# A two-lane recurrent and mixture kernel: the order of the engines' work between two turns is changed

## The edit

The order of work changes on four engines; no instruction is added or removed.

1. PE: the transpositions of xn move ahead of the last two expert outputs; those of zn stay. The products run k before decay, and the second lane's values follow the tail's transpositions.
2. ACT drains k before decay, lane 1's values after the tail's rows and each lane's queries right behind its shift, and copies r's masked halves (front_r) of lane 0 before the keys and of lane 1 after them.
3. DVE divides the context of bank h (ctx_hi) of each lane first, and that of bank y (ctx_lo) of both lanes at the end.
4. DVE computes the root between the two lanes' shifts.
5. POOL computes the root's pow before rd, and starts rd only when rootT is there.

```diff
@@ -553,9 +553,11 @@
 
             both = range(LANES)
 
-            def front_turned(i, g):
+            def turned_x(i, g):
                 ready(pe, i, g, "xn")
                 transposes(i, g, "xnT", xn[g])
+
+            def turned_z(i, g):
                 ready(pe, i, g, "zn")
                 transposes(i, g, "znT", zn[g])
 
@@ -564,15 +566,14 @@
                     route(i, g)
                 for g in both:
                     drained(pe, i, g, "znT")
+                    product(i, g, "k", WT["Wk0"][:], znT[g][:])
                     product(i, g, "decay", w_decay[:], znT[g][:])
-                    product(i, g, "k", WT["Wk0"][:], znT[g][:])
                 for g in both:
                     product(i, g, "r", WT["Wr0"][:], znT[g][:])
 
-            def front_values(i):
-
-                for g in both:
-                    token_product(i, g, "v", znT[g], WT["Wv0"][:], range(TILES), P)
+            def front_values(i, g):
+
+                token_product(i, g, "v", znT[g], WT["Wv0"][:], range(TILES), P)
 
             def front_level(i):
                 for g in both:
@@ -594,13 +595,15 @@
                     if n + 1 < E:
                         for g in both:
                             expert_in(i, g, n + 1)
+                    if next_front and n + LANES >= E:
+                        turned_x(i + 1, n + LANES - E)
                     for g in both:
                         expert_out(i, g, n)
                 for g in both:
                     mix(i, g)
                 for g in both:
                     if next_front:
-                        front_turned(i + 1, g)
+                        turned_z(i + 1, g)
                     mixed(i, g)
 
             def tail_turned(i):
@@ -645,10 +648,12 @@
                     context(i, g, "ctx_hi", (2, 3))
 
             for g in both:
-                front_turned(0, g)
+                turned_x(0, g)
+                turned_z(0, g)
             pe.wait_ge(prep_done, 2)
             front_products(0)
-            front_values(0)
+            for g in both:
+                front_values(0, g)
             for g in both:
                 diag(0, g)
             pe.wait_ge(pool_set, 1)
@@ -663,8 +668,9 @@
             def turn(i):
                 main(i, True)
                 front_products(i + 1)
-                front_values(i + 1)
+                front_values(i + 1, 0)
                 tail_turned(i)
+                front_values(i + 1, 1)
                 if i == 0:
                     pe.wait_ge(qkv_set, 3)
                 tail_queries(i)
@@ -762,8 +768,8 @@
                 front_hi(i)
                 for g in both:
 
+                    drain(i, g, "k", kF[g][:], ACT.Copy)
                     drain(i, g, "decay", decay[g][:], ACT.Sigmoid, bias=neg_bw[:], scale=-1.0)
-                    drain(i, g, "k", kF[g][:], ACT.Copy)
                 for g in both:
                     drain(i, g, "r", r_sig[g][:], ACT.Sigmoid)
 
@@ -832,9 +838,8 @@
                 af(xk[g][:], now(g), ACT.Identity, bias=less_k[:], scale=WT["mu_k"][:])
                 drains(af(xr[g][:], now(g), ACT.Identity, bias=less_r[:], scale=WT["mu_r"][:]), g, "xn1T")
 
-            def tail_q(i):
-                for g in both:
-                    drain(i, g, "q", qT[g][:], ACT.Relu, bias=WT["bq"][:])
+            def tail_q(i, g):
+                drain(i, g, "q", qT[g][:], ACT.Relu, bias=WT["bq"][:])
 
             def tail_kv(i, g):
                 for m, name in enumerate((own(i, "kv_lo"), own(i, "kv_hi"))):
@@ -876,17 +881,18 @@
                 main(i, True, last_out)
                 mixed(i)
                 front_first(i + 1)
-                for g in both:
-                    front_values(i + 1, g)
+                front_values(i + 1, 0)
                 tail_rows(i)
+                front_values(i + 1, 1)
                 for g in both:
                     tail_shift(i, g)
-                tail_q(i)
+                    tail_q(i, g)
                 for g in both:
                     tail_kv(i, g)
+                front_r(i + 1, (0,))
                 for g in both:
                     tail_key(i, g)
-                    front_r(i + 1, (g,))
+                front_r(i + 1, (1,))
                 for g in both:
                     tail_ffn(i, g)
                 tail_end(i)
@@ -900,7 +906,8 @@
             for g in both:
                 tail_shift(TURNS - 1, g)
                 tail_kv(TURNS - 1, g)
-            tail_q(TURNS - 1)
+            for g in both:
+                tail_q(TURNS - 1, g)
             for g in both:
                 tail_key(TURNS - 1, g)
             for g in both:
@@ -1154,19 +1161,22 @@
                 return tiles[:, :, 0:AH * DEN].rearrange("p j (h d) -> p j h d", d=DEN)
 
             def tail_ctx(i):
-                for g in both:
-                    halves = [(name, slice(2 * m, 2 * m + 2), heads_of(name, g))
-                              for m, name in enumerate((own(i, "ctx_lo"), own(i, "ctx_hi")))]
-                    for name, js, ps in halves:
+                halves = [[(name, slice(2 * m, 2 * m + 2), heads_of(name, g))
+                           for m, name in enumerate((own(i, "ctx_lo"), own(i, "ctx_hi")))] for g in both]
+
+                def divided(g, name, js, ps):
+                    drains(tt(att[g][:, js, :].rearrange("p j (h d) -> p j h d", d=AD), ps[:, :, :, 0:AD],
+                              rden[g][:, js, :].unsqueeze(3).to_broadcast([P, 2, AH, AD]), ALU.mult), g, name)
+
+                for g in both:
+                    for name, js, ps in halves[g]:
                         full(dve, i, g, name)
                         last = ts(dmax[g][:, js, :], ps[:, :, :, AD], EPS_DENOM, None, ALU.max)
                     step(i, last)
                     step(i, nc.vector.reciprocal(rden[g][:], dmax[g][:]))
-                    for name, js, ps in halves:
-                        drains(tt(att[g][:, js, :].rearrange("p j (h d) -> p j h d", d=AD),
-                                  ps[:, :, :, 0:AD],
-                                  rden[g][:, js, :].unsqueeze(3).to_broadcast([P, 2, AH, AD]), ALU.mult),
-                               g, name)
+                    divided(g, *halves[g][1])
+                for g in both:
+                    divided(g, *halves[g][0])
 
             def tail_sum(i, g):
                 ready(dve, i, g, "ysum")
@@ -1254,9 +1264,9 @@
                 for g in both:
                     tail_xn1(i, g)
                 front_route(i + 1)
-                for g in both:
-                    tail_shift(i, g)
+                tail_shift(i, 0)
                 front_root(i + 1)
+                tail_shift(i, 1)
                 for g in both:
                     front_diag(i + 1, g)
                 tail_kvm(i)
@@ -1440,8 +1450,9 @@
                 tail_gate(i)
                 ready(pool, i, LANES - 1, "xn1")
                 front_rk(i + 1)
+                front_root(i + 1)
+                ready_both(pool, i + 1, "rootT")
                 front_r(i + 1)
-                front_root(i + 1)
                 front_lo(i + 1)
                 start(i + 1)
                 tail_gate1(i)
```

## The program it belongs to

```python
xn = layernorm(x)
s = L0_attn(xn)        # layernorm again; decay = sigmoid(z@Wx@Ww+bw), k, v, r = sigmoid(z@Wr)
                       # state = (1-decay)*state + k v^T; out = r.state, over 256 tokens; out @ Wo
g = silu(L0_ffn(xn))   # 8 experts, the top 2 of a sigmoid router, share = top / (sum of top)
x = x + s * g
xn = layernorm(x)
s = L1_attn(xn)        # linear attention, 16 heads: relu(q), relu(k), ctx/denom, + x, layernorm
g = silu(L1_ffn(xn))   # xr, xk mix x with the token before; sigmoid(xr Wr) * (relu(xk Wk)^2 Wv)
x = x + s * g
```

## Baseline

| what | value |
|---|---|
| median of 3 runs | 599.22 us (597.45 to 599.86) |
| profiled execution, its own time | 597.92 us |
| its span | 596.1 us |
| granted TensorE clock | 0.975 of full speed |
| PE busy | 531.4 us (89%) |
| DVE busy | 507.9 us (85%) |
| ACT busy | 404.4 us (68%) |
| POOL busy | 368.8 us (62%) |

### One profiled run, no edit

One profiled execution on the slowest core, in us unless ns is written; L12 is line 12 of the kernel. 1 busy time (PEld: TensorE's weight loads), 2 busy tenths in 40 slices (PEclk: granted clock), 3 DMA queues, 4 the chain that ended last, 5 costly groups with the idle time before them and its releaser, 6 DMA issues. The chain is left out here.

```text
span 596.1 us, 18167 instructions
## 1 busy us (share of the span) xinstructions
PE 531.4 (89%) x6694; PEld 428.2 (72%) x6694; DVE 507.9 (85%) x1429; ACT 404.4 (68%) x840; POOL 368.8 (62%) x376
## 2 busy tenths in 40 slices
PE   3689989999989998999989999899989999899491
PEld 2468957887678876788578876788667885788471
DVE  5887598988988899988989889989999869887757
ACT  5536786668847878569856788479775688538252
POOL 4855356656866477764876468764777637664414
PEclk9979999999999999999999999999999999999786
DMA  8064012711154020730136110640207211540101
GB/s 258 6 209 114 2 37 68 204 55 37 36 178 146 0 71 18 210 97 19 53 124 157 44 51 22 179 143 1 71 21 218 52 36 35 157 133 2 36 1 36
DMA packets 47492, 49.74 MB, mean 83 GB/s; under 512 B 5952, under 2 KB 30528, under 8 KB 47296
## 3 DMA queue, kind: packets, MB, share of 16 engines
q1 hardware_dynamic: 47424, 48.75, 28.2%
HBM read 44.27 MB, written 4.46 MB: 82 GB/s over the span
## 5 line engine op out<-in xcount | busy, mean ns | idle before, releaser
L714 ACT ACTIVATE act_sq<-u 128x512 f32<-128x512 f32 x128 | 76.1, 624 | 106.0 <-DVE u L984 79.8
L500 PEld LDWEIGHTS bank_y<-late,act_sq 128*128 128x128 f32 x1024 | 124.1, 193 | 13.8 <-ACT act_sq L714 9.4
L500 PE MATMUL bank_y<-late,act_sq 128*128 128x128 f32 x1024 | 126.9, 277 | 3.5 <-ACT act_sq L714 3.5
L1347 POOL TENSOR_TENSOR kF<-kF,tot 128x256 f32<-128x256 f32 x96 | 90.1, 959 | 63.4 <-PE bank_c L468 34.5
L975 DVE TENSOR_TENSOR rF<-rF,tot 128x512 f32<-128x512 f32 x96 | 88.3, 961 | 14.8 <-PE bank_c L477 8.6
L984 DVE SCALAR_TENSOR_TENSOR u<-bank_h,cw_b 128x512 f32<-128x512 f32 x128 | 82.7, 681 | 11.4 <-ACT act_sq L714 5.0
L491 PE MATMUL bank_h<-xnT_hi,w_hi 128*128 128x512 f32 x128 | 58.7, 459 | 8.3 <-DVE att L1166 4.5
L1317 POOL TENSOR_TENSOR rs<-ve,minus_half 128x4 f32<-128x4 f32 x32 | 35.3, 1104 | 27.3 <-DVE ve L943 27.2
L492 PE MATMUL bank_h<-xnT_hi,w_lo 128*128 128x512 f32 x128 | 51.3, 400 | 0.0
L493 PE MATMUL bank_h<-xnT_lo,w_hi 128*128 128x512 f32 x128 | 51.2, 400 | 0.0
L1421 POOL TENSOR_TENSOR o_out<-att,gate 128x512 f32<-128x512 f32 x14 | 17.8, 1274 | 52.4 <-DVE att L1186 52.4
(11 more groups left out here) (173 smaller groups left out, 1346.3 us busy)
## 6 DMA issues: line engine op xcount, KB each, us to landing
cw_b<-cw_rows SPq DMA_DIRECT2D x128, 256.0 KB, 4.5
x_in<-x SPq DMA_DIRECT2D x16, 256.0 KB, 5.1
x_res<-x SPq DMA_DIRECT2D x16, 256.0 KB, 3.2
out<-o_out SPq DMA_DIRECT2D x16, 256.0 KB, 2.3
late<-in_late SPq DMA_DIRECT2D x1, 1024.0 KB, 8.3
cw_rows<-rootT SPq DMA_DIRECT2D x64, 4.0 KB, 1.4
w_tile<-in_w SPq DMA_DIRECT2D x1, 512.0 KB, 7.0
early<-in_early SPq DMA_DIRECT2D x1, 483.5 KB, 6.2
```

The lines of the kernel that those rows point to most:

```text
L500: last = mm(at("moe", g)[:, j * P:(j + 1) * P], act_sq[g][:, j * P:(j + 1) * P], w2[:, e, :], start=(e == 0 and j == 0), stop=(e == E - 1) ...
L714: af(act_sq[g][:], u[g][:], ACT.Square).then_inc(done["act_sq"][g], 1)
L1347: tt(left, left, pairs(g, l)[:, :, 1:2].to_broadcast([P, G // (2 * half), half]), ALU.mult).then_inc(done["kF_level"][g], 1)
```

## Forecast, written ahead of the run

The prediction took no one engine as the limit in the seven turnovers, TensorE stopping at handovers and VectorE almost unbroken; 1.4 us per turn, seven times, made 10 us, so 589.0 us, range 582.0 to 597.0.

## Timing with the edit

New time over old: 0.9861, so faster.

The changed kernel takes 590.81 us (median of 4 runs, 590.31 to 592.1) against 599.18 us for the kernel before (median of 4 runs, one more than in the table above), a ratio of 0.9861 with a 95% interval of 0.9845 to 0.9876. The profiled execution spans 588.8 us where the one before spanned 596.1.

A forecast was written before the change was run, and what follows sets the result against it.

The forecast's parts named there:

- The mechanism named for TensorE in the middle of the turnover: Turnover's middle: lane 0's queries drained before lane 1's shift remove most of TensorE's 0.81 us wait for qT.
- 1 us in the middle and 0.5 us at the end: Parts of each turnover's saving said to count; the start's 0.8 us overlaps with VectorE; 1.4 us per turn taken.
- VectorE must follow: VectorE in the turnover: with POOL held from rd until rootT stands, its small operations take about 2.5 us less.
- a later rd costs nothing: POOL's rd comes at about 300 us instead of 295.5; called slack, as ScalarE copied it only at 301.3 us.
- The half microsecond at the first hidden products: Turnover's end: dividing the upper bank first takes away TensorE's 0.64 us stop; half a microsecond should remain.
- The start: Turnover's start: 0.8 us on TensorE, overlapping with VectorE and so not counting in full.
- The slow side: Root operations stay long, rootT near 300 us, rd, rF and squared keys 0.5 us later; 603 us; slower by over 0.5%: 0.09.

The follow-up runs named there:

- old front: Changed kernel with the transpositions of xn behind the last expert outputs and decay ahead of k, as before; 592.89 us against 599.29, ratio 0.9889.

## Review

### Why the time came out as forecast, and which steps of the forecast failed

The forecast was 589.0 us (582 to 597) from 1.4 us per turn; the kernel took 590.81 us, from 1.17 us per turn. The mechanism named for TensorE in the middle of the turnover was right. That the total came so near is partly luck: the orders of TensorE and ScalarE, with the new division, shorten a turn by about 1.5 us without any help, and POOL's and VectorE's new orders, which the forecast held to be needed, take about 0.3 us of it back. The forecast's own sum is also loose: 1 us in the middle and 0.5 us at the end make 1.5 before anything of the start is counted, and it took 1.4.

**The main cause is the queries' order on ScalarE.** In the kernel before, both lanes' shifts (two passes of 0.8 us for each lane) stood ahead of the first lane's queries. Lane 0's upper keys and values need the bank that holds its queries, so TensorE stopped 0.81 us there, and behind that stop stood the rest of its work of the turnover, up to kv_sums (the sums of keys and values) and the second layer's value gate. With each lane's queries drained right behind its own shift, and nothing else changed, the kernel took 593.3 us against 599.49: 6.2 us, against 8.4 us for the whole change. With this one order put back in the changed kernel it took 595.75 us against 599.29, and the stop was back at 0.82 us. The forecast had said that most of the 0.81 us would go; 0.86 us went, as the keys and values of both lanes then run one after the other. The shares overlap: without the queries' order the rest of the change still brought 3.5 us (599.29 - 595.75).

**Where the gain passes on to the next turn.** Behind the turnover POOL computes ysum (the second layer's attention plus xn), and VectorE's product of rF at level 1 of the recurrence runs beside it. In the traces of six kernels that product ends 3.5 to 3.7 us after ysum starts, and from its end to the end of the turn all six take 21.9 to 22.0 us. Times in us from the last expert's input ahead of the turnover to the first one behind it, and on, in one turn of each:

| kernel | first expert input | ysum starts | rF's product ends | length of this turn |
|---|---|---|---|---|
| before | 41.03 | 43.49 | 47.17 | 69.10 |
| queries' order alone | 40.21 | 42.66 | 46.28 | 68.22 |
| whole change | 39.48 | 42.46 | 45.98 | 67.93 |
| whole change, queries behind both shifts | 40.34 | 42.80 | 46.35 | 68.31 |
| whole change, old front on TensorE and ScalarE | 39.90 | 42.49 | 46.00 | 67.94 |
| whole change, POOL's and VectorE's old orders | 39.46 | 42.30 | 45.83 | 67.76 |

In the changed kernel ysum starts right behind POOL's work before it. So what comes sooner at the first expert input counts only in part there: the queries' order brings 0.86 us at that input and 0.34 us at ysum, the front 0.42 and 0.03 us.

**"VectorE must follow" failed.** The forecast held that VectorE, busy without a break, had to be shortened by 2.5 us through holding POOL back, or the gain on TensorE would be lost. Without POOL's and VectorE's new orders the other orders brought 589.65 us against 600.43, a ratio of 0.9824 where the whole change has 0.9861; and those two orders alone brought 599.6 us against 600.43, within the noise. The effect itself is there: picked took 0.29 us and not 1.35. But in the kernel before VectorE waited 0.65 us for kv_sums ahead of kvm, and shortening it alone raised that wait to 1.13 us. And where TensorE had become faster and VectorE had not, there was still slack: kvm started 33.72 us after the last expert's input and not 33.03, but TensorE's products that read it started at 36.71 us, against 36.73 with the whole change. ScalarE's sigmoid ahead of the gate came 0.36 us later (37.01 against 36.65), and POOL, being free, still began the gate 0.15 us sooner (37.72 against 37.87). Being busy was taken for being the limit.

**That a later rd costs nothing failed.** The forecast called it slack, as ScalarE copied rd only later still; it left out the work that POOL has behind rd. In the changed kernel ScalarE waits 0.93 us for rd, and from rd to the end of ysum, 17.4 us later (295.15 to 312.53 us), POOL has no idle time, while with POOL's and VectorE's old orders it had 1.08 and 1.89 us to spare. So ysum starts at 42.46 to 42.61 us in the middle of the run whichever of the front, the values, the masks or the division is put back, and these turns take 67.90 to 68.06 us; with POOL's and VectorE's old orders ysum starts at 42.11 to 42.31 us, and they take 67.57 to 67.76 us.

**The half microsecond at the first hidden products counted for nothing.** Dividing the upper bank first does take away TensorE's 0.64 us stop. But the product of rF at level 1 then runs longer beside POOL's ysum (3.28 us and not 2.68), and it ends 45.98 us after the last expert's input with the new order and 45.97 with the old; the kernel with the old division took 591.29 us against 600.43, a ratio of 0.9843. What was won was given back by the end of that product.

**The start was sized too low, and is worth almost nothing behind POOL's hold.** The forecast expected 0.8 us on TensorE at the turnover's start, not to be counted in full. Counted from the last expert's input, the first product came after 13.22 us (280.32 - 267.10) in place of 14.51 (284.14 - 269.63), 1.29 us sooner; lane 1's transpositions of xn1 then wait 0.44 us for VectorE, and 0.42 us remain at the first expert input (39.48 us, against 39.90 with the old front). As POOL reaches ysum no sooner, the turns in the middle of the run stay as long. With the old front the kernel took 592.89 us, a ratio of 0.9889 in place of 0.9861, which is 1.7 us in all; the profile shows 0.76 us of it in the last turnover.

**The slow side did not come**, because the root operations did become short. Part of its mechanism is real: with rd started right behind the root pow and root between the shifts, the root operations stayed long, rootT stood 10.67 us after VectorE's first router transposition (302.84 - 292.17) in place of 7.53 (295.08 - 287.55), and the kernel took 607.55 us. But rd was not late there, as the forecast's slow side has it (it started 6.54 us after that transposition, against 7.60 with the hold); late was the second shift, for which TensorE stopped 1.94 us.

Left open is how much each of the other orders brings by itself. A turn in the middle of the run takes about 69.08 us before, 68.24 with the queries' order alone, 67.6 to 67.8 with all of TensorE's and ScalarE's orders and the division, and 67.95 with the whole change. So these others together bring about 0.6 us, of which the hold leaves 0.3. Each of them was put back only with the hold in place, where it cost at most 0.05 us in such a turn. POOL's hold and VectorE's new place for the root were taken back only together, so that it is the hold that costs the 0.3 us rests on the rows of POOL above, and not on a run of its own.

### What to carry to other kernels

When a lane's drain waits behind another lane's longer work on the same engine, look for the bank that the drain frees: one reordering of drains was worth 6.2 us by itself, where a change of many orders brought 8.4. An engine with no idle time in a stretch isn't thereby its limit; look at the first wait behind the stretch, and at when its results are read. When work is held back, look also at what its own engine has to do behind it. An order that takes a stop away is worth something only up to the next meeting point with an engine that didn't move, so measure the parts of a change one at a time, also the part that makes another one bearable.

### What the runs showed of the hardware

Two small VectorE operations with both inputs in SBUF lasted until the POOL operation beside them was done: picked takes 1.35 us beside rd or xnT_lo and 0.29 us without, share 0.76 and 0.18 us. The Trainium skill, "SBUF — State Buffer", "Who interferes with whom", says that such a VectorE instruction contends with a GpSimd instruction that reads SBUF; the traces agree, 0.29 against 1.35 us.

POOL's pow was an exception that I had not expected. It takes 2.90 us for 16 elements per partition, and a shift on VectorE with two SBUF inputs, begun 0.41 us after it, ran in its usual 0.75 us, where the last shift beside rd took 1.76 us. In the kernel before, four shifts stood beside the pow, each of 0.75 us. So the long pow hardly holds VectorE up, as far as POOL's durations, which are rough in these traces, can be trusted. The Trainium skill, "SBUF — State Buffer", "SBUF: two separate sides", has the pair held for the whole instruction; for pow the measurement says otherwise.

The slower kernel, with rd not held until rootT stands, paid twice for its stop in some turns. After TensorE's 1.94 us stop its granted clock was 0.54 in the next 3.7 us, near the lower of its two levels of 1.2 and 2.4 GHz, and the two products behind the stop (L419 and L427 of lane 1) took 2.04 and 1.84 us where 1.02 and 1.05 us are usual. The table by stretch of that kernel (us, busy and count of PE, PEld, DVE, ACT and POOL, then PEclk, DMA share and GB/s):

```profile
302.00:304.30 2.30, 0.38 (x4) 0.19 (x2) 2.27 (x4) 0.33 (x1) 2.30 (x3) 1.00 0.03 3
304.30:308.00 3.70, 3.68 (x17) 2.46 (x20) 2.31 (x5) 1.55 (x3) 1.46 (x2) 0.54 0.07 11
308.00:312.00 4.00, 3.92 (x149) 3.72 (x148) 3.53 (x5) 2.43 (x5) 2.09 (x2) 1.00 0.70 156
```

It did not happen each time. In the turn before, the same kernel had the same stop and kept its clock at 1.00 in the next 3.6 us:

```profile
234.38 1.13 PE L419 MATMUL bank_y<-xk,late 128*128 128x512 f32 x2 [1.94 <-DVE xk L1135]
```

The turn with the clock kept took 69.94 us, the one after it, with the clock lowered, 71.42 us; in the two turns that followed, the clock fell again behind the same stop. The 0.81 us stops of the kernel before left the clock at 1.00 over the same work (295 to 304 us). So where the clock fell, the 1.94 us stop cost 1.5 to 1.8 us more in the work behind it (71.42 - 69.94; 1.02 + 0.79).
